# The last two groups of a layernorm, graph-step and expert kernel: z transposed at items 8 and 10, routing between the last items, gates replicated three slots later, no side buffer for z

**Profile.** How to read it: one execution, slowest core, us unless ns; L and a number is a source line. 1 busy time by engine, 2 the same in 40 slices (tenths; PEclk the granted TensorE clock), 3 DMA queues, 4 the chain that set the end, 5 groups by cost and what they waited for, 6 DMA issues and landing times.

```text
span 532.0 us, 9196 instructions
## 1 busy us (share of the span) xinstructions
PE 517.8 (97%) x2799; PEld 453.6 (85%) x2799; DVE 439.0 (83%) x1012; ACT 305.9 (57%) x541; POOL 112.0 (21%) x174
## 2 busy tenths in 40 slices
PE   5999999999999999999999999999999999999796
PEld 4788997997799888998799878998899788988685
DVE  5888777779967997789967997789877996589985
ACT  6323434449635885459545884469545882159584
POOL 1204004204150412213240412222230412030100
PEclk9999999999999999999999999999999999999999
DMA  4040011099326972198327962298328841260151
GB/s 133 2 118 0 1 41 40 16 268 235 61 59 138 288 145 62 45 262 209 59 59 172 268 134 59 67 275 184 50 57 222 233 79 20 71 231 19 42 198 41
DMA packets 139359, 62.04 MB, mean 117 GB/s; under 512 B 102614, under 2 KB 133964, under 8 KB 137420
## 3 DMA queue, kind: packets, MB, share of 16 engines
q1 hardware_dynamic: 139340, 61.81, 46.7%
HBM read 47.90 MB, written 13.89 MB: 116 GB/s over the span
## 4 chain that ended last, share of the span: by engine, by line
PE 82%; DVE 8%; DMA 3%; ACT 2%; issue 2%; SPq 2%; POOL 1%; DVEq 0%; ACTq 0%; POOLq 0%
PE bank L1129 21%; PE bank L1131 21%; PE bank L1130 21%; PE bank L1306 10%; PE bank L1313 5%; DVE work L989 2%; DMA x0q<-x_rows 2%; DVE scs L678 1%; PE bank L1255 1%; ACT work L610 1%; DMA x_rows<-x 1%; SPq L338 1%; DVE bn L682 1%; DMA work<-in_adj_dram 1%; DVE Q L1097 1%
## 5 line engine op out<-in xcount | busy, mean ns | idle before, releaser
L678 DVE TENSOR_TENSOR scs<-work,scs 128x512 fp32r<-128x512 f32 x132 | 97.4, 739 | 1.9 <-ACT scs L482 0.5
L610 ACT ACTIVATE work<-bank,cols 128x512 f32<-128x512 f32 x128 | 86.8, 679 | 16.5 <-PE bank L1131 16.4
L482 ACT ACTIVATE scs<-work 128x512 fp32r<-128x512 f32 x132 | 83.0, 629 | 18.9 <-DVE work L989 17.5
L1306 PE MATMUL bank<-scs,w2s 128*128 128x512 f32 x256 | 80.7, 396 | 0.0
L1131 PE MATMUL bank<-M,GT 128*128 128x384 f32 x192 | 64.2, 335 | 0.0
L1129 PE MATMUL bank<-M,GT 128*128 128x384 f32 x192 | 64.2, 334 | 0.0
L1130 PE MATMUL bank<-M,GT 128*128 128x384 f32 x192 | 64.2, 334 | 0.0
L989 DVE TENSOR_TENSOR work<-work,GT 128x512 f32<-128x512 f32 x90 | 61.1, 685 | 3.2 <-issue 1.4
L423 POOL TENSOR_TENSOR mv<-bn 128x8 f32<-128x8 f32 x16 | 6.7, 418 | 240.6 <-DVE bn L682 240.6
L1306 PEld LDWEIGHTS bank<-scs,w2s 128*128 128x128 f32 x256 | 47.8, 188 | 10.8
L1129 PE MATMUL bank<-zT,w1s 128*128 128x512 f32 x128 | 52.1, 407 | 0.9 <-ACT work L610 0.4
(11 more groups left out here) (193 smaller groups left out, 1227.5 us busy)
## 6 DMA issues: line engine op xcount, KB each, us to landing
GT<-comb_rows SPq DMA_DIRECT2D x8, 1536.0 KB, 7.1
Q<-comb_rows SPq DMA_DIRECT2D x16, 512.0 KB, 7.2
GT<-comb_rows SPq DMA_DIRECT2D x7, 1024.0 KB, 5.8
xn<-in_x_dram SPq DMA_DIRECT2D x16, 256.0 KB, 4.1
GT<-comb_rows SPq DMA_DIRECT2D x7, 512.0 KB, 4.4
res_rows<-scr SPq DMA_DIRECT2D x12, 256.0 KB, 2.6
x_rows<-x SPq DMA_DIRECT2D x12, 256.0 KB, 2.6
x0q<-x_rows SPq DMA_DIRECT2D x24, 128.0 KB, 4.0
```

The costliest lines, as they stand in the source:

```text
L482: return nc.scalar.activation(dst, src, ACT.Copy)
L610: nc.scalar.activation(hid[:, i % 2, :], bank[UP_BANK[i % 3]][:, :], ACT.Gelu, bias=cols[:, B1_COL + e:B1_COL + e + 1]).then_inc(gelu_done, 1)
L678: return v.tensor_tensor(dst, src, hi.bitcast(FP32), ALU.subtract)
L1306: pe.matmul(bank[SUM_BANK[b]][:, :], w2s[:, k, e, :], scs[:, i % RING, 0, :], start=(e == 0 and k == 0), stop=False)
```

**Starting point.**

| | us |
|---|---|
| median of 3 runs | 533.34 (532.8 to 533.89) |
| the profiled execution's own time | 534.12 |
| its span in the profile | 532.0 |
| TensorE busy (PE) | 517.8 (97%) |
| VectorE busy (DVE) | 439.0 (83%) |
| ScalarE busy (ACT) | 305.9 (57%) |
| GpSimd busy (POOL) | 112.0 (21%) |

**Reference program.**

```python
def gnn(x, adj, alpha, w, d, fc_w, fc_b):          # x: (16, 512, 128)
    h = einsum('bnd,ed->bne', x, fc_w) + fc_b
    alph = sigmoid(alpha)[:, None]
    w_eff = w * clip(d, 0, 1) @ w.T
    for _ in range(8):
        ax = einsum('nm,bmd->bnd', adj, h)
        h = h + (alph * 0.5 * (ax - h) + h @ w_eff - h + x) / 8
    return h

def ffn(tokens, router_w, w1, b1, w2, b2):         # 8 experts, 128 x 128
    probs = softmax(tokens @ router_w.T)
    rw, re = top_k(probs, 2)
    rw = rw / maximum(rw.sum(-1, keepdims=True), 1e-12)
    combine = zeros((N, 8)).at[arange(N)[:, None], re].set(rw)
    out = tokens
    for e in range(8):
        out = out + combine[:, e:e+1] * (gelu(tokens @ w1[e] + b1[e], approximate=True) @ w2[e] + b2[e])
    return out

x = x + gnn(layernorm(x), adj, ...)
x = x + ffn(layernorm(x), router_w, w1, b1, w2, b2)
```

**Change tried.** In the iteration that ends with the experts of group 6, z is transposed at items 8 and 10 instead of 10 and 12, the logits are made at slot 14 instead of 17, `route_start` and the first part of `route_on` stand among the last items, and `add_out` of the first batch comes after the routing. The tanh on ScalarE stands ahead of the copy of the second sum. In the last group four up products, instead of two, stand ahead of the wait for `ct_high` and the gate replication; the transpose of the second sum of group 6 comes behind two of those up products, into bank 0, and its `add_out` behind item 0. The output stores of group 6 are issued after the gate loads of group 7. The side buffer `zT_next` and its copy to zT (`move_zt`, in every iteration but the first) go; the last group's second batch uses the buffer x0s instead.

```diff
@@ -114,7 +114,6 @@
         resq = sb("resq", [P, GB, N])
         zt = sb("zt", [P, GB, N])
         zT = sb("zT", [P, 2, GB, N], F32R)
-        zT_next = sb("zT_next", [P, 2, N], F32R)
         rt = sb("rt", [P, 6, T, E])
         rm = sb("rm", [P, 10, T])
         cc = sb("cc", [P, T, 4, E])
@@ -191,7 +190,6 @@
         h8_mm, x1_add = sem("h8_mm"), sem("x1_add")
         z_ready, res_ready = sem("z_ready"), sem("res_ready")
         zt_mm, zt_hi, zt_lo = sem("zt_mm"), sem("zt_hi"), sem("zt_lo")
-        zt_moved = sem("zt_moved")
         z_kept, zq_in, z_turned = sem("z_kept"), [sem(f"zq_in{b}") for b in range(GB)], sem("z_turned")
         lg_mm, rt_own, rt_pre, rt_tanh, comb_ready = (sem(n) for n in ("lg_mm", "rt_own", "rt_pre", "rt_tanh", "comb_ready"))
         rep_mm = sem("rep_mm")
@@ -223,14 +221,14 @@
         H8_BANK = [4, 5, 6, 7]
         REP_ITEMS = [0, 2, 6, 8, 14]
         REP_BANK, REP_PE = [3, 7], 6
-        Z_SCALE, Z_AT = 5, [10, 12]
+        Z_SCALE, Z_AT = 5, [8, 10]
         BY_PE = GROUPS - 2
         ROUTE_AT = [0, 1, 3, 4]
         UP_BANK, SUM_BANK = [4, 5, 6], [0, 1]
         X0_BANK, X0_SETUP = [2, 5], [6, 7]
         CREP_BANK, FR_BANK, V2_BANK = [1, 0, 3], [0, 2, 7], 0
         ZT_FIRST = [7, 6]
-        ZT_BANK, OT_BANK, LG_BANK = [7, 3], [2, 6], 7
+        ZT_BANK, OT_BANK, LG_BANK = [7, 3], [2, 0], 7
 
         x_v = x.rearrange("(g b) (t p) c -> g b p t c", b=GB, p=P)
         out_v = out.rearrange("(g b) (t p) c -> g b p t c", b=GB, p=P)
@@ -248,9 +246,11 @@
 
             return R * (2 * b + half)
 
-        def zt_part(s, b):
-
-            return zT_next[:, s, :] if b == GB - 1 else zT[:, s, b, :]
+        def zt_part(s, b, last=False):
+
+            if last and b == GB - 1:
+                return x0s[:, s, 0:NT // 2].rearrange("p t b c -> p (t b c)")
+            return zT[:, s, b, :]
 
         def wait_low(engine, h, i):
 
@@ -397,10 +397,9 @@
                 if g < GROUPS - 1:
                     blocks_of_z(g)
                     store_blocks(g - 1)
-                else:
-                    store(g - 1)
             expert_weights(GROUPS - 1)
-            store(GROUPS - 1)
+            for h in range(GROUPS - 2, GROUPS):
+                store(h)
             sp.wait_ge(out_stored, 1 + 128 * BY_PE + 32 * (GROUPS - BY_PE))
 
 
@@ -565,7 +564,7 @@
             def high_z(turn, b, banks=ZT_BANK):
 
                 act.wait_ge(zt_mm, GB * turn + b + 1)
-                high(zt_part(0, b), bank[banks[b]][:, :]).then_inc(zt_hi, 1)
+                high(zt_part(0, b, turn == 1), bank[banks[b]][:, :]).then_inc(zt_hi, 1)
 
             def high_turned_z(g, b):
                 act.wait_ge(z_turned, GB * (g - 1) + b + 1)
@@ -574,11 +573,6 @@
             def route_tanh(h):
                 act.wait_ge(rt_pre, h + 1)
                 nc.scalar.activation(rm[:, 4, :], rm[:, 3, :], ACT.Tanh, scale=0.5).then_inc(rt_tanh, 1)
-
-            def move_zt(h):
-
-                act.wait_ge(zt_lo, GB * h + GB)
-                high(zT[:, :, GB - 1, :], zT_next[:, :, :]).then_inc(zt_moved, 1)
 
             def copy_comb(h):
 
@@ -622,17 +616,16 @@
                 item_high(h, ITEMS - 1)
                 if more:
                     high_turned(g + 1)
+                if g is not None and not more:
+                    route_tanh(g)
                 if not more:
                     copy_sum(h, 1)
                 if more:
                     for b in range(GB):
                         high_turned_z(g, b)
-                if g is not None and not more:
-                    route_tanh(g)
 
             def iteration(g, first=False, final=False):
                 if not first:
-                    move_zt(g - 1)
                     high_gt(g, 3, 3)
                     route_tanh(g - 1)
                 for p in range(2):
@@ -665,7 +658,6 @@
             with act.Fori(1, GROUPS - 1) as g:
                 iteration(g)
             iteration(GROUPS - 1, final=True)
-            move_zt(GROUPS - 1)
             experts(GROUPS - 1)
 
 
@@ -954,7 +946,8 @@
 
             def low_z(g, b, banks=ZT_BANK):
                 dve.wait_ge(zt_hi, GB * g + b + 1)
-                low(zt_part(1, b), bank[banks[b]][:, :], zt_part(0, b)).then_inc(zt_lo, 1)
+                last = banks is ZT_BANK
+                low(zt_part(1, b, last), bank[banks[b]][:, :], zt_part(0, b, last)).then_inc(zt_lo, 1)
 
             def turn_z(g, b):
                 dve.wait_ge(zq_in[b], 64 * g)
@@ -999,8 +992,14 @@
 
                 for i in range(ITEMS):
                     scale_item(h, i, g is None and i < REP_PE)
+                    if i == 0 and g is None:
+                        add_out(h - 1, 1)
                     if i >= 1:
                         item_low(h, i - 1)
+                    if i == ITEMS - 2 and g is not None and not more:
+                        route_start(g)
+                    if i == ITEMS - 1 and g is not None and not more:
+                        route_on(g, 0)
                     if Z_SCALE <= i < Z_SCALE + 2 and g is not None:
                         scale_z(g, 0, i - Z_SCALE)
                     if i == ITEMS - 5 and more:
@@ -1008,10 +1007,6 @@
                     if i - 1 in Z_AT and g is not None and not more:
                         low_z(g, Z_AT.index(i - 1))
                 item_low(h, ITEMS - 1)
-                if not more:
-                    add_out(h, 0)
-                if g is not None and not more:
-                    route_start(g)
                 if more:
                     for b in range(GB):
                         turn_z(g, b)
@@ -1021,12 +1016,14 @@
                         low_turned_z(g, b)
                     low_gt(g + 1, 0, 0)
                 elif g is not None:
-                    for part in range(4):
+                    for part in range(1, 4):
                         route_on(g, part)
                 if more:
                     turn_y(h, 1)
                 else:
-                    add_out(h, 1)
+                    add_out(h, 0)
+                    if g is None:
+                        add_out(h, 1)
                 if more:
                     low_gt(g + 1, 1, 1)
                     low_gt(g + 1, 2, 2)
@@ -1246,14 +1243,14 @@
                         if tiles[-1] == NT - 1:
                             last.then_inc(done, 1)
 
-            def logits(h):
+            def logits(h, final=False):
                 pe.wait_ge(zt_lo, GB * h + GB)
                 for b in range(GB):
                     for half in range(2):
                         first = P - R - quarter(b, half)
                         for s in range(2):
                             last = pe.matmul(bank[LG_BANK][:, 0:H], rts[:, first:first + P],
-                                             zt_part(s, b)[:, half * H:(half + 1) * H],
+                                             zt_part(s, b, final)[:, half * H:(half + 1) * H],
                                              start=(b + half + s == 0), stop=(b + half + s == 3))
                 last.then_inc(lg_mm, 1)
 
@@ -1287,21 +1284,21 @@
                             pe.wait_ge(gelu_done, ITEMS * h + s - 2)
                         elif g is not None:
                             pe.wait_ge(x1_add, NT * g + s + 1)
-                        elif UP_BANK[s] in OT_BANK:
-                            pe.wait_ge(out_add, 1 + GB * h)
-                        if s == E:
-                            pe.wait_ge(zt_moved, h + 1)
                         mm3(bank[UP_BANK[s % 3]][:, :], w1s[:, 0, e, :], w1s[:, 1, e, :],
-                            zT[:, 0, b, :], zT[:, 1, b, :], True, True).then_inc(up_mm, 1)
+                            zt_part(0, b, g is None), zt_part(1, b, g is None), True, True).then_inc(up_mm, 1)
                         if s == 1 and g is None:
+                            transpose_out(h - 1, 1)
+                        if s == 3 and g is None:
                             pe.wait_ge(ct_high, h + 1)
                             replicate(h, 0)
-                        if 1 <= s < REP_PE and g is None:
-                            replicate(h, s)
+                        if 3 <= s < REP_PE + 2 and g is None:
+                            replicate(h, s - 2)
                     i = s - LAG
                     if i >= 0:
                         b, e = i // E, i % E
                         pe.wait_ge(sc_hi, ITEMS * h + i + 1)
+                        if i == 0 and g is None:
+                            pe.wait_ge(out_add, 1 + GB * h)
                         for k in range(2):
                             pe.matmul(bank[SUM_BANK[b]][:, :], w2s[:, k, e, :], scs[:, i % RING, 0, :],
                                       start=(e == 0 and k == 0), stop=False)
@@ -1316,8 +1313,8 @@
                         transpose_z(g, Z_AT.index(s))
                     if s == ITEMS - 1 and not more:
                         transpose_out(h, 0)
-                    if s == ITEMS + 1 and g is not None and not more:
```

(5 more changed lines are left out.)

**Effect.** The edit hardly moved the run time (-0.24%).

Twelve executions after the change had a median of 531.97 us (531.45 to 533.83), against 533.22 us for twelve of the kernel before: a ratio of 0.9976 (95% interval 0.9967 to 0.9985), 1.25 us faster. The profiled execution has a span of 529.5 us.

A forecast was written before the change was run, and what follows sets the result against it. TensorE was taken to set the pace, with the end moving with the last group's first down product. Gates 1, up products 1.4 and clock 3, less 2 for item pace, gave about 3.3 us off: 530.3 us, range 529.2 to 532.2.

The forecast's parts named there:

- The clock: TensorE behind the wait for the last group's gates: no clock drop, some 0.2 us spared on each of about 15 matmuls, 3 us.
- The path behind the first down product: Last group, first to last down product: TensorE runs without a gap, so the end moves with the first one's start.
- My sum: Start of the last group's first down product: 1 (gates) + 1.4 (up products) + 3 (clock) - 2 (item pace), about 3.3 us sooner.
- Gates sooner: Hand-over to the last group: comb_out 1 us sooner, with the 0.68 us addition off its path and the high-part wait filled.
- The early z: Group 6 on TensorE: the earlier transpose of z may hold TensorE for some tenths.
- Two up products into the wait: Last group on TensorE: two up products, six matmuls of about 0.24 us, move into the idle time, 1.4 us saved.
- the pace of the first items: Last group: first items go at the pace of gate product, high part, Gelu, not TensorE's, giving back about 2 us.
- The loop: Up to the last two groups: TensorE sets the pace; dropping ScalarE's copy of z is worth at most a few tenths.
- the gate transfers: Last group's gates by DMA, late at item 8 before: they go ahead of the output stores, so no stall is expected.

**Why the prediction was wrong.**

The prediction was 530.3 us, 3 us below the kernel before, range 529.2 to 532.2. Measured were 531.97 us, 1.25 us below it: the direction was right, the median is inside the range, and the gain was less than half of the forecast. Positions in a trace are given below from a mark ahead of the change, GpSimd's last addition to the output of an earlier group.

**The main cause of the gain** is that two up products, 1.4 us of matmuls, moved into TensorE's wait of 2.10 us for the last group's gates, and that the first gate starts 0.47 us sooner. The trace of the kernel after has its end 1.47 us sooner. About 0.45 us of this is the clock, as measured with that wait filled by matmuls that nobody reads; the other 1.04 us is the new order. In line with that, the executions of the kernel before in which the clock stayed at 1.00 have a median of 532.92 us, still 0.95 us above the change, though the two sets were not taken side by side. With only the replication of the gates put back behind two up products instead of four the kernel took 534.49 us against 531.97; with only the start of the routing put back behind the last item it took 533.54 us. The two are not terms to be added, and neither kernel is faster than the one before: each undone part makes TensorE wait anew.

**The clock: the term that was mis-sized.** I put 3 us on TensorE's clock, from 0.2 us on each of about 15 matmuls. The mechanism was there: before, the granted clock fell to 0.78 and 0.87 in two 5 us stretches behind the 2.10 us wait, and after the change it stays at 1.00. The size was not. With the wait of the kernel before filled by nine matmuls that nobody reads, the clock stayed at 1.00, and the stretch from the first replicated gate to the end of the first complete down product shrank only from 6.75 to 6.30 us, 0.45 us (0.63 us in the medians, 533.73 to 533.1, interval up to no change). Two things were missed. Fewer matmuls were slow: the same work at full clock is 5.1 us (six replications of 0.23, four up products of 0.70, 0.93 for the first down product), so at most 1.6 us was there to gain. And most of that was shared with another limit, the item chain of gate product, high part and Gelu. The clock also does not fall in every execution: of 51 executions of the kernel before, 25 had a mean granted clock of 0.995 and a median of 533.78 us, and 15 had 1.00 and 532.92 us. The trace that I read was one with 0.995.

**The path behind the first down product: the step that failed beside it.** My sum gave the start of the first down product, and I let the end move with it, since TensorE ran without a gap from there before. In the traces the first down product came 2.77 us sooner, not far from the 3.3 us of the sum. But the end came only 1.47 us sooner: from that start to the last output addition it was 20.54 us before and is 21.84 us after. Two things stand behind the first down product that were not there. Two of the gate replications now follow it, 0.46 us. And its last matmul waits for VectorE's subtraction for item 0's low part, which takes 2.57 us instead of 0.68; this adds 0.82 us. That the sum came near at the first down product is luck. Ahead of it the trace has 0.47 us for the gates, 1.4 for the two up products, 1.6 for the slow matmuls and 0.46 for the two replications that went behind it, less 1.2 of waits, 2.8 us, where I had 1 + 1.4 + 3 - 2. The clock term was 1.4 us too high and the gates 0.5 us, but 0.8 us of waits too many and the replications that I had not counted made up for two thirds of that.

**The block of the subtraction: not foreseen.** The change puts the addition of group 6's second sum behind item 0. GpSimd's residual sum waits for it, starts at 502.65 and falls on the subtraction. With the residual sum left out the subtraction took 0.68 us, the first down product started where it did after the change (63.03 and 63.01 us from the mark), the end came 0.80 us sooner in the trace, and the time was 531.32 us. With the addition put ahead of item 0 the end came 0.85 us sooner in the trace, and the time was 531.48 us. In both cases the medians, 0.65 and 0.5 us below the change, are not clear of noise by themselves; the traces carry the size. The same sum left out of the kernel before changed nothing that can be seen (533.69 against 533.73 us).

**Gates sooner: right at VectorE, half at TensorE.** I expected comb_out 1 us sooner. It came 0.88 us sooner, since the 0.68 us addition left its path and the first routing steps filled the wait at the last item. But the first gate replication came only 0.47 us sooner, because TensorE, working in order, still had the fourth up product in hand until 500.72, when the gates had been ready since 500.26.

**The early z: underrated.** I had it hold TensorE for some tenths. TensorE waited 1.13 us for it, at 481.73, and then had no gap until the first gate replication at 500.72. So the 0.46 us for which the gates lay ready are at least in part the price of the earlier transpose. No run tests a later z with the rest of the change in place, and what it would give back at the end is open. On VectorE, which leads to comb_out, the early z and the early logits cost no wait, although the last Gelu of group 6 waits 1.15 us: it does routing in the meantime. With the early logits kept and the routing put back behind the last item it waited 1.06 us.

**Two up products into the wait, and the pace of the first items: right.** 1.4 us of matmuls moved ahead of the gates, and the 2.10 us wait went. For the slower pace of the items I took 2 us off. From the first gate to the end of the first complete down product TensorE needs 3.25 us for its work (four replications, two up products, the down product) and took 5.27, so 2.0 us are waits. But 0.8 of them are the blocked subtraction, so the item chain that I had in mind has 1.2 us; its largest part is a wait of 0.73 us for the Gelu of the third item, which is there also without GpSimd's sum.

**The loop and the gate transfers: right.** I allowed a few tenths at most for dropping the copy of z; between the first and the last of GpSimd's additions to the output the kernels take 307.25 and 307.29 us, so it is none. Item 8's gate no longer waits for its transfer.

**What the order of the replications costs.** In the trace of the kernel with the replications behind two up products TensorE waits 1.87 us for the bank of an earlier gate, held up by the blocked subtraction, and the clock is 0.72 behind it. But eight of its ten executions had a mean clock of 0.998 or more, as the kernel after the change has, and a median of 534.37 us. So the order with its waits makes nearly all of the 2.5 us. How much of it the block adds was not measured: the kernel before has the same order and does not feel the block.

**What to carry to other kernels.**

- A sum of savings up to some operation is a saving at the end only if nothing new stands behind that operation: list what the change moves behind it. Here 1.3 of 2.8 us were lost there.
- A slow clock behind a wait is worth the difference to the next limit, not the extra time of the slow matmuls: count the same stretch at full clock, add the chain of the other engines, and check in several executions whether the clock falls each time.
- When an operation is moved, look at who waits for it. Here a 0.68 us addition on VectorE released a 2.38 us sum on GpSimd, and moving the one by an item put the other on VectorE's critical subtraction. A wait on an engine counts, too, when the engine has no gap from there to the critical place, as with TensorE's 1.13 us for z.
- Traces of two kernels are compared from a mark ahead of the change: here 1.0 of the 2.5 us between the spans was setup. Where only some executions show an effect, such as a low clock, compare the median of those without it before calling it the cause.

**What the runs showed of the hardware.**

VectorE's 128x512 subtraction with both operands in SBUF stands still while GpSimd's sum of 1,024 columns, also read from SBUF, runs: it ended 0.56 us behind GpSimd's end (505.59 against 505.03), as if it had started there. The same holds where less of the sum was left: with the addition ahead of item 0 it took 1.41 us and ended 0.55 us behind GpSimd's end (504.88 against 504.33), and in the kernel before 1.16 us and 0.55 us (505.34 against 504.79). A gate product with one operand in a PSUM bank was not held: two took 1.28 us in the kernel before, inside GpSimd's 502.40 to 504.79, while the subtraction behind them took 1.16. The timeline of the kernel before:

```profile
502.79 1.28 DVE L989 TENSOR_TENSOR work<-work,bank 128x512 f32<-128x512 f32 x2 [0.54 <-PE bank L1277]
504.18 1.16 DVE L678 TENSOR_TENSOR scs<-work,scs 128x512 fp32r<-128x512 f32 x1
```

The Trainium skill, page "SBUF — State Buffer", section "Who interferes with whom", says that a VectorE instruction with two SBUF inputs contends with a GpSimd instruction that reads SBUF, and that one with at most one SBUF input, outside the 2-port modes, does not. The traces agree in both halves, with 2.57 against 0.68 us for the first and 1.28 us for two products for the second.

TensorE's granted clock differs between executions of the same program. Of 51 executions of the kernel before, 25 had a mean of 0.995 over the whole span, as the trace has in which it fell behind the 2.10 us wait, and 15 had 1.00. For the others only this mean is on record, not the place of the fall.
